# Block-wise expert dispatch beside the attention, and gate/up products from two rounded parts

## The chip, the cores and the metric

The kernel runs on one core of a Trainium2 chip. The metric is the device time of one execution in microseconds (us), from the program's start to its end; the core works alone, so it is also the slowest. The TensorE clock that was granted has two levels, 1.2 GHz (0.50 in the profile) and 2.4 GHz (1.00).

## The reference, cut to what matters

One sequence of 2048 tokens with 128 features passes four residual steps in float32:

```
x = x + attention_a(layernorm(x))     # 16 heads of 8, causal, q = k = v
x = x + ffn(layernorm(x))
x = x + attention_b(layernorm(x))     # w_qkv, all keys, w_proj, b_proj
x = x + ffn(layernorm(x))             # the same weights again

ffn(z): logits = z @ router_w.T                   # 8 experts
        top-2 of softmax(logits), weights made to sum to 1
        out = sum over experts of w_e * ((silu(z @ w_gate[e]) * (z @ w_up[e])) @ w_down[e])
```

w_gate and w_up are 8 x 128 x 512, w_down is 8 x 512 x 128. Only the two chosen experts of a token contribute.

## The kernel before, in words

**Attention (n = 0 causal, n = 1 full).** The work goes by segments: 4 blocks of 512 queries (b) times 4 groups of 4 heads (i), and in a segment by steps, one tile of 128 keys each: 160 steps in the causal attention, 256 in the full one. A step is two pairs of score products on TensorE (L1246, bf16 parts of float32), two exponentials of 128x1024 on ScalarE (L654), and four value products (L1276, float32). In the full attention VectorE takes a half of some exponentials over (the steps that `vector_steps` lists, eight passes each, L866 to L900). A hand-written order, the loop over p in `attention_products` and `attention_vector`, puts the end work of a segment (copy, turn, normalise) and of a block (layernorm, transposes, router logits) between later steps. On GpSimd the causal attention clears the later keys in each diagonal step (L500, `clear_later_keys`), and the value product waits for that.

**Routing.** Once all logits are there, `router` finds the top two experts of every token (16 tiles at a time), `token_weights` the two weights, and `slots` numbers the slots: each expert gets units of 256 slots, padded at the end. SyncE writes the normalised tokens and their 8 weights to DRAM (`token_rows`), while VectorE and TensorE (`slot_products`) build from one-hot products a table that says for every slot which token it holds.

**Units (`ffn_products`, `ffn_act`, `ffn_vector`, `move_rows`).** A unit is 256 slots of one expert. GpSimd gathers its rows by two indirect DMAs (L566). TensorE turns them (L1370, `turn_tokens`), VectorE copies the result to `zgT` (L1052), TensorE makes the gate and up products in three parts of 2, 1 and 1 chunks of 128 features (L1378, `gate_up`), ScalarE the silu (L667), VectorE the product with the up half (L1077, hT), TensorE the down product (L1386, `down`) part by part, VectorE scales it by the weights (L1088), and GpSimd scatters it with two indirect DMAs to `choice_rows` (L579). TensorE's order in a unit is: gate and up, down of part 0, the turning of the next unit's rows, down of parts 1 and 2. GpSimd's order is: gather of unit u+2, then store of unit u. Float32 products appear in the trace as two instructions each, one for each part of the stationary operand.

**The queue of SyncE** at the start, in order: rows of the first two blocks, `clear_rows` (spare rows of `qa` and `ka` set to zero, and rows of ones in `ka`, L410), `load_experts`, rows of the last two blocks.

Of the kernel before, what the change touches and what calls it, by code (L numbers as in the profile page):

```python
# [11 lines left out]
U32 = mybir.dt.uint32  # L12
I32 = mybir.dt.int32
# [17 lines left out]
NT = 2 * (MAX_UNITS + 2)  # L31
ZW = D + EXPERTS
PAD = P
FCH = FF // P
# [29 lines left out]
LOGITS_AT = (9, 12)  # L64
RSQRT_START = 1597463007.0
# [46 lines left out]

def hybrid_kernel(nc, x_in, w_qkv, w_proj, b_proj, router_w, w_gate, w_up, w_down, out):
# [5 lines left out]
    token_dram = [nc.dram_tensor(f"token_rows{n}", [N_TOK + PAD, ZW], F32).ap() for n in range(2)]  # L119

    choice_dram = [nc.dram_tensor(f"choice_rows{n}", [TOP_K * N_TOK + 2 * PAD, D], F32).ap() for n in range(2)]

    shift_dram = nc.dram_tensor("shift_rows", [GROUPS, 2, SHIFT_ROWS, 2, N_TOK], BF16).ap()
    rows_by_half = rows_dram.rearrange("s (g p j) r n -> s g j r p n", p=2, j=2)

    with ExitStack() as ctx:
        def sb(name, shape, dt=F32):
            return ctx.enter_context(nc.sbuf_tensor(name, shape, dt))

        def sem(name):  # L130
            return ctx.enter_context(nc.semaphore(name))

        x = sb("x", [P, TILES, D])
        zx = sb("zx", [P, TILES, ZW])
# [21 lines left out]
        ka = sb("ka", [P, GROUPS, 2, N_TOK], BF16)  # L156
# [36 lines left out]
        best = [sb(f"best{c}", [P, TILES]) for c in range(2)]  # L193
        pick = sb("pick", [P, TILES])
        e2 = sb("e2", [P, TILES])
        den = sb("den", [P, TILES])
        w1 = sb("w1", [P, TILES])
        w2 = sb("w2", [P, TILES])
# [3 lines left out]
        iota = sb("iota", [P, P], F16)  # L202
        iota_hi = sb("iota_hi", [P, NT])
        unit_no = sb("unit_no", [P, MAX_UNITS + 1])
        token_no = sb("token_no", [P, TOP_K * TILES, NT], F16)
        pad_row = sb("pad_row", [P, 1])
# [7 lines left out]
        slot = sb("slot", [P, TOP_K * TILES])  # L214
        slot_hi = sb("slot_hi", [P, TOP_K * TILES], mybir.dt.int32)
        slot_lo = sb("slot_lo", [P, TOP_K * TILES])
        pads = sb("pads", [P, NT])
        second = sb("second", [P, NT])
        pad_half = sb("pad_half", [P, NT])
        token = sb("token", [P, NT])  # L220
        shifted = sb("shifted", [P, NT])
        row_of = sb("row_of", [P, NT], U32)
        row_to = sb("row_to", [P, NT], U32)
        row_in = sb("row_in", [P, 2], U32)
        row_out = sb("row_out", [P, 2], U32)
        zero_rows = sb("zero_rows", [PAD, ZW])
        w_pick = sb("w_pick", [P, 2, EXPERTS])
        w_slot = sb("w_slot", [P, 2])
# [10 lines left out]

        sg = in_room([FCH, UNIT])  # L240
        hT = in_room([FCH, UNIT])
        zgT = in_room([1, UNIT])[:, 0, :]
        y = in_room([2, D])
        zg = in_room([2, ZW])
        left = in_room([TILES, EXPERTS])
        unit_of = in_room([MAX_UNITS + 1, EXPERTS])
        unit_end = in_room([MAX_UNITS + 1, EXPERTS])
        hit = in_room([TOP_K * TILES, EXPERTS]).rearrange("p (c t) e -> p c t e", c=TOP_K)
        top = in_room([TOP_K * TILES, EXPERTS]).rearrange("p (c t) e -> p c t e", c=TOP_K)
# [4 lines left out]
        lo_hit = in_room([TOP_K * TILES, P], F16)  # L254
        hi_val = in_room([TOP_K * TILES, NT], F16)
        wg = sb("wg", [P, EXPERTS, FF])
        wu = sb("wu", [P, EXPERTS, FF])
# [29 lines left out]
        s_warm = sem("table_warm")  # L287
# [3 lines left out]
        s_e2, s_e2in = sem("second_exp"), sem("second_gap")  # L291
        w_in = sem("experts_loaded")
# [1154 lines left out]
```

## Time and profile before

| | |
|---|---|
| median of 3 runs | 1118.19 us (1117.18 to 1122.16) |
| the profiled execution, its own time | 1119.04 us |
| its span, first to last instruction | 1117.3 us |
| busy: TensorE, ScalarE, VectorE, GpSimd | 962.9, 819.1, 632.7, 218.5 us |
| mean granted TensorE clock | 0.949 |

The span is 1.7 us shorter than the execution's own time, which has what lies around the first and the last instruction. Busy shares are means over stages with different limits, so the stages are read apart: the causal attention up to about 290 us, routing, 20 units up to 448, joining and the qkv products up to 513, the full attention up to 950, routing, 18 units up to 1102, and the output.

### The profile page before, as it was taken

What the parts mean: (1) busy time and instruction counts of PE and PEld (TensorE: products, weight loads), DVE (VectorE), ACT (ScalarE), POOL (GpSimd) and SP (SyncE); (2) the same over time, 40 slices, a digit from 0 to 9 for tenths busy, and PEclk for the clock granted to TensorE, in tenths of its full rate; (3) what the DMA queues carried; (4) which work ended last, traced back from release to release, by engine and by line L of the source; (5) the groups of instructions that cost most, each with busy time, mean ns of one, the idle gap of its engine ahead of it and who ended that gap; (6) DMA issues with size and microseconds to landing.
All of it is one profiled execution on the core that took longest, in us unless ns stands there. A gap on an engine that the chain in (4) does not pass through costs nothing.

```text
span 1117.3 us, 19462 instructions
## 1 busy us (share of the span) xinstructions
PE 962.9 (86%) x6799; PEld 394.1 (35%) x6799; DVE 632.7 (57%) x1603; ACT 819.1 (73%) x1020; POOL 218.5 (20%) x319
## 2 busy tenths in 40 slices
PE   3999999999539998667999999999999999359992
PEld 1232222222228887221222222222222222248882
DVE  7243012000455554376999788878887885655453
ACT  2899999999314443177999999999999999024441
POOL 2432211111116666000010000000000000026662
PEclk9999999999759999888999999999999999769997
DMA  7897000000011111377000000000000000101114
GB/s 196 136 267 197 1 1 1 1 1 1 1 51 46 48 47 44 93 188 197 12 12 9 2 9 14 10 2 1 1 1 1 1 2 1 40 20 49 45 49 132
DMA packets 57320, 53.89 MB, mean 48 GB/s; under 512 B 6823, under 2 KB 52496, under 8 KB 57072
## 3 DMA queue, kind: packets, MB, share of 16 engines
q1 hardware_dynamic: 51144, 41.14, 14.5%
q0 software_dynamic: 5056, 10.70, 3.5%
q8 instruction: 50, 0.82, 0.3%
q10 hardware_dynamic: 1040, 0.98, 0.3%
q14 instruction: 30, 0.25, 0.1%
HBM read 31.43 MB, written 21.18 MB: 47 GB/s over the span
## 4 chain that ended last, share of the span: by engine, by line
PE 53%; ACT 13%; DVE 10%; DMA 8%; issue 7%; SPq 6%; POOL 2%; POOLq 0%; DVEq 0%; ACTq 0%
PE ps L1276 21%; PE ps L1246 16%; ACT ring L654 12%; PE ps L1378 6%; PE ps L1386 3%; DMA ring<-token_rows,row_in 3%; DMA choice_rows<-ring,row_out 2%; DMA score_rows<-zT 1%; POOL ring L566 1%; PE ps L1284 1%; SPq L387 1%; SPq L333 1%; DMA score_rows<-ring 1%; PE ps L1160 1%; SPq L410 1%
## 5 line engine op out<-in xcount | busy, mean ns | idle before, releaser
L654 ACT ACTIVATE ring<-ps 128x1024 f32<-128x1024 f32 (+3 forms) x832 | 699.1, 1059 | 29.0 <-PE ps L1246 22.2
L1276 PE MATMUL ps<-ring,vs 128*32 128x512 f32 (+3 forms) x3328 | 435.9, 586 | 0.4 <-DVE zT L743 0.2
L1246 PE MATMUL ps<-qa,ka 51*128 51x512 bf16 (+4 forms) x1664 | 286.8, 377 | 35.2 <-ACT ring L654 15.7
L1246 PEld LDWEIGHTS ps<-qa,ka 51*128 51x128 bf16 (+1 forms) x1664 | 72.7, 93 | 434.1 <-ACT ring L654 407.0
L566 POOL DMA_INDIRECT ring<-token_rows,row_in x80 | 77.5, 968 | 493.6 <-DVE row_in L1023 435.1
L667 ACT ACTIVATE ring<-ps 128x256 f32<-128x256 f32 (+1 forms) x114 | 51.8, 454 | 134.0 <-PE ps L1378 134.0
L1276 PEld LDWEIGHTS ps<-ring,vs 128*32 128x32 f32 x3328 | 70.5, 108 | 117.5 <-issue 101.1
L816 DVE COPY out_room<-ps 128x512 f32<-128x512 f32 x32 | 22.0, 688 | 150.4 <-PE ps L1276 150.4
L1378 PE MATMUL ps<-ring,wg 128*128 128x256 f32 x304 | 93.8, 391 | 1.2 <-DVE ring L1052 1.2
L500 POOL TENSOR_SCALAR_AFFINE_SELECT ring<-ring 128x256 f32<-128x256 f32 x128 | 51.3, 407 | 216.2 <-ACT ring L654 214.7
L1378 PE MATMUL ps<-ring,wu 128*128 128x256 f32 x304 | 92.6, 387 | 0.0
L1386 PE MATMUL ps<-wd,ring 128*128 128x128 f32 x608 | 82.8, 279 | 3.1 <-DVE ring L1077 2.0
L1077 DVE TENSOR_TENSOR ring<-ring,ps 128x256 f32<-128x256 f32 (+1 forms) x114 | 55.0, 508 | 48.3 <-ACT ring L667 48.1
L579 POOL DMA_INDIRECT choice_rows<-ring,row_out x76 | 75.4, 992 | 29.9 <-issue 22.2
L1386 PEld LDWEIGHTS ps<-wd,ring 128*128 128x128 f32 x608 | 75.5, 191 | 11.5 <-DVE ring L1077 8.0
L866 DVE TENSOR_SCALAR temps<-ps 128x512 f32<-128x512 f32 x72 | 49.5, 687 | 51.1 <-PE ps L1246 51.1
L667 ACT ACT_TABLE_LOAD x38 | 48.8, 1283 | 27.3 <-DVE bounds L1006 26.6
L1378 PEld LDWEIGHTS ps<-ring,wu 128*128 128x128 f32 x304 | 59.4, 195 | 8.6
L1378 PEld LDWEIGHTS ps<-ring,wg 128*128 128x128 f32 x304 | 56.4, 196 | 8.5 <-issue 2.0
L900 DVE SCALAR_TENSOR_TENSOR ring<-temps 128x512 f32<-128x512 f32 x72 | 49.9, 692 | 11.1 <-DMA score_rows<-ring 3.3
L875 DVE SCALAR_TENSOR_TENSOR temps<-temps 128x512 f32<-128x512 f32 x72 | 51.0, 708 | 2.5
L890 DVE SCALAR_TENSOR_TENSOR temps<-temps 128x512 f32<-128x512 f32 x72 | 50.4, 700 | 0.0
(173 smaller groups left out, 604.1 us busy)
## 6 DMA issues: line engine op xcount, KB each, us to landing
qa<-score_rows SPq DMA_DIRECT2D x62, 96.0 KB
ka<-score_rows SPq DMA_DIRECT2D x16, 288.0 KB, 5.2
ring<-choice_rows SPq DMA_DIRECT2D x16, 256.0 KB, 4.9
score_rows<-zT SPq DMA_DIRECT2D x7, 384.0 KB, 4.5
score_rows<-ring SPq DMA_DIRECT2D x6, 384.0 KB, 5.2
token_rows<-zx SPq DMA_DIRECT2D x8, 272.0 KB, 3.6
wg<-in_L_ffn_w_gate_dram SPq DMA_DIRECT2D x8, 256.0 KB, 6.3
wu<-in_L_ffn_w_up_dram SPq DMA_DIRECT2D x8, 256.0 KB, 5.4
```

The lines of the kernel that those rows point to most:

```text
L500: pool.affine_select(out=corner, in_=corner, compare_op=ALU.is_ge, fill=0.0, base=0, pattern=[[0, 2], [1, P]], channel_multiplier=-1).then ...
L566: pool.indirect_dma_start(zg[:, j, :], None, token_dram[n], bass.IndirectOffsetOnAxis(ap=row_in[:, j:j + 1], axis=0)).then_inc(s["ga"], 16)
L579: pool.indirect_dma_start(choice_dram[n], bass.IndirectOffsetOnAxis(ap=row_out[:, j:j + 1], axis=0), y[:, j, :], None).then_inc(s["sc"], 16)
L654: act.activation(probs[pr][:, st % depth, 0:heads, 0:w], ps[:, 2 * slot:2 * slot + heads, 0:w], ACT.Exp, scale=SCALE).then_inc(s["ex"], 1)
L667: act.activation(sg[:, fs, :], ps[:, fs, 0:UNIT], ACT.Silu).then_inc(s["sl"], 1)
L875: dve.scalar_tensor_tensor(out=f, in0=y, scalar=-EXP_ROUND, in1=a, op0=ALU.add, op1=ALU.subtract).then_inc(s["ch"], 1)
L890: dve.scalar_tensor_tensor(out=a, in0=a, scalar=EXP_D, in1=v, op0=ALU.add, op1=ALU.mult).then_inc(s["ch"], 1)
L1077: dve.tensor_tensor(hT[:, fs, :], sg[:, fs, :], ps[:, fs, UNIT:2 * UNIT], ALU.mult).then_inc(s["h"], 1)
L1246: ins = pe.matmul(ps[:, 2 * slot + jj, 0:w], ka[rows, i, pr, P * t:P * (t + 1)], qa[rows, q % Q_RING, pr, BLK - w:BLK], start=True, stop=True)
L1276: ins = pe.matmul(ps[32 * h:32 * (h + 1), 6 + q % 2, BLK - w:BLK], vs[:, t, c0:c0 + 32], probs[pr][:, st % (RING0, RING1)[pr], j, 0:w], st ...
L1378: ins = pe.matmul(ps[:, f, UNIT * c:UNIT * (c + 1)], w[:, e, P * f:P * (f + 1)], zgT[:, :], start=True, stop=True)
L1386: ins = pe.matmul(ps[:, 5, D * j:D * (j + 1)], hT[:, f, P * j:P * (j + 1)], wd[:, e, f, :], start=f == 0 and j == 0, stop=f == FCH - 1, sk ...
```

## The change

Routing is done block by block inside the attention's order instead of once behind it. Every expert has a region of 2048 slots in DRAM (`slot_rows`), filled with padding rows beforehand. A block of 512 tokens is routed (`router(n, b)`), ranked on TensorE (`rank_products`), given its slots (`slots(n, b)`), and its rows, each with its weight and its target row in two fields at the front, are scattered by GpSimd (`dispatch`), eight indirect DMAs for a block. The table of slots, its one-hot products and the write of `token_rows` go. A unit's rows now lie together, so one indirect DMA of 128 pairs of rows gathers them. Only the last block is routed and dispatched behind the attention.

The gate and up weights are split on VectorE during the causal attention into an upper part, rounded to float32r, and the remainder (`split_weights`); the tokens are split likewise in `copy_tokens`. A float32 product becomes three float32r products into one accumulator. The upper weights share memory with the key rows `ka`, so they are stored to DRAM and loaded again near the end of each attention (`load_upper`), and the clearing of `ka`'s spare rows leaves the start. One of the full attention's shared exponentials (t = 8 of group 1) goes back to ScalarE in each of blocks 1 to 3.

```diff
-        if t in ((2, 5, 13) if i == 0 and b > 0 else (2, 5, 8, 11, 14)):
+        if t in ((2, 5, 13) if i == 0 and b > 0 else (2, 5, 11, 14) if i == 1 and b > 0 else (2, 5, 8, 11, 14)):
...
+SPLIT_AT = tuple(range(60, 108, 3))
+RANK_SEG = ((6, 8, 12), (4, 8, 12))
+RANK_AFTER = 5
+SECOND_AT = ((34, 66, 114), (90, 154, 218))
+WEIGHTS_AT = ((36, 68, 117), (92, 156, 220))
...
+            def fill_slots(n):
...
+                for k in range(0, last, 21):
+                    sp.dma_start(units[:, k:k + 21, :],
+                                 pad_rows[:, :, :].rearrange("p (o j) w -> p o (j w)", o=1).broadcast_to(
+                                     [P, 21, 2 * ROW])).then_inc(s_fill, 16)
...
+                        if g == NBLK - 1:
+                            fill_slots(0)
...
+                    for k in range(2 * EXPERTS):
+                        sp.wait_ge(s_upper, 2 * k + 1)
+                        sp.dma_start(upper_dram[k], temps[:, k % TEMPS, :]).then_inc(s_stored[k // 2 % 2], 16)
+                    fill_slots(1)
...
-                sp.wait_ge(s["cw"], n + 1)
-                for g in range(NBLK):
-                    ts = slice(TPB * g, TPB * (g + 1))
-                    sp.dma_start(tokens[:, ts, :], zx[:, ts, :]).then_inc(s["tw"], 16)
...
+            def load_upper(n, i):
...
+                pool.wait_ge(attn[n]["sc"], 2 * LAST[n][GROUPS * (NBLK - 1) + i] + 2)
+                for e in (2 * i, 2 * i + 1):
+                    pool.dma_start(upper[:, e, :, :], upper_dram[2 * e:2 * e + 2].rearrange("c p f -> p c f")).then_inc(
+                        u_in[i == GROUPS - 1], 16)
...
+            def dispatch(n, b, half=None):
...
+                pool.wait_ge(s["slot"], NBLK * n + b + 1)
+                pool.wait_ge(s["cw"], NBLK * n + b + 1)
+                for c in range(TOP_K) if half is None else (half,):
+                    if c:
+                        pool.wait_ge(s_copied, NBLK * n + b + 1)
+                    for t in range(TPB):
+                        source = z_second[:, t, :] if c else zx[:, TPB * b + t, :]
+                        pool.indirect_dma_start(slot_dram[n], bass.IndirectOffsetOnAxis(
+                            ap=slot_row[:, c, TPB * b + t:TPB * b + t + 1], axis=0), source, None).then_inc(s["dp"], 16)
 
             for q in range(7, len(SEGS)):
                 clear_later_keys(q)
+                if q == 8:
+                    pool.wait_ge(s_fill, 16 * 3)
+                    pool.wait_ge(ffn[0]["sc"], 16)
+                if 8 <= q < 8 + 2 * (NBLK - 2):
+                    dispatch(0, (q - 8) // 2, q % 2)
+                if q in (13, 14):
+                    dispatch(0, 2, (q - 13))
+                    load_upper(0, q - 13)
 
             def move_rows(n):
                 s = ffn[n]
-                pool.wait_ge(s["tw"], 16 * NBLK * (n + 1))
-                pool.wait_ge(s["sc"], 16)
+                dispatch(n, NBLK - 1)
+                pool.wait_ge(s["dp"], 16 * TOP_K * TILES)
 
                 def gather(unit):
...
-                    for j in range(2):
-                        pool.indirect_dma_start(zg[:, j, :], None, token_dram[n],
-                                                bass.IndirectOffsetOnAxis(ap=row_in[:, j:j + 1], axis=0)).then_inc(s["ga"], 16)
+                    pool.indirect_dma_start(zg[:, :, :].rearrange("p j w -> p (j w)"), None,
+                                            slot_dram[n].rearrange("(r j) w -> r (j w)", j=2),
+                                            bass.IndirectOffsetOnAxis(ap=at[:, 0:1], axis=0)).then_inc(s["ga"], 16)
...
             def attention_exps(n):
                 s = attn[n]
                 for st, (q, t, w) in enumerate(STEPS[n]):
+                    if st in SECOND_AT[n]:
+                        second_exp(n, SECOND_AT[n].index(st))
...
+            def split_weights(k):
...
+                dve.tensor_copy(temps[:, k % TEMPS, :].bitcast(F32R), w_in_full[:, e, c, :]).then_inc(s_upper, 1)
+                dve.wait_ge(s_upper, 2 * k + 1)
+                dve.tensor_tensor(w_lower[:, e, c, :], w_in_full[:, e, c, :], temps[:, k % TEMPS, :], ALU.subtract).then_inc(s_upper, 1)
...
+                    if n == 0 and p in SPLIT_AT:
+                        split_weights(SPLIT_AT.index(p))
+                    for b in range(NBLK - 1):
+                        if p == rank_at(n, b) + 1:
+                            slots(n, b)
+                        if p == WEIGHTS_AT[n][b]:
+                            token_weights(n, b)
...
                 def copy_tokens(u):
                     dve.wait_ge(s["tz"], u + 1)
-                    dve.tensor_copy(zgT[:, :], ps[:, 4, 0:UNIT]).then_inc(s["zc"], 1)
+                    dve.tensor_copy(zgT[:, 0, :], ps[:, 4, 0:UNIT]).then_inc(s["zh"], 1)
+                    dve.wait_ge(s["zh"], u + 1)
+                    dve.tensor_tensor(zgT[:, 1, :], ps[:, 4, 0:UNIT], zgT[:, 0, :].bitcast(F32), ALU.subtract).then_inc(s["zc"], 1)
...
                     for f in range(*FF_PARTS[k]):
-                        for c, w in enumerate((wg, wu)):
-                            ins = pe.matmul(ps[:, f, UNIT * c:UNIT * (c + 1)], w[:, e, P * f:P * (f + 1)], zgT[:, :],
-                                            start=True, stop=True)
+                        fs = slice(P * f, P * (f + 1))
+                        for c in range(2):
+                            dst = ps[:, f, UNIT * c:UNIT * (c + 1)]
+                            pe.matmul(dst, w_lower[:, e, c, fs], zgT[:, 0, :], start=True, stop=False)
+                            pe.matmul(dst, upper[:, e, c, fs], zgT[:, 1, :], start=False, stop=False)
+                            ins = pe.matmul(dst, upper[:, e, c, fs], zgT[:, 0, :], start=False, stop=True)
```

## Rows read from the trace of the kernel before

**Rows 1.** Windows by stage: length, busy of TensorE, weight load, VectorE, ScalarE, GpSimd; granted clock, DMA.

```profile
13.00:290.00 277.00, 254.98 (x2024) 68.68 (x2024) 59.77 (x218) 257.13 (x321) 56.33 (x145) 1.00 0.31 75
...
327.00:448.00 121.00, 115.66 (x680) 102.92 (x680) 58.49 (x202) 51.64 (x79) 77.40 (x79) 0.97 0.16 44
...
513.00:950.00 437.00, 426.55 (x3134) 98.20 (x3130) 358.08 (x686) 430.63 (x500) 5.60 (x4) 0.99 0.04 11
```

**Rows 2.** Groups of ScalarE by form, 513 to 950 us: busy us, mean ns.

```profile
L654 ACT ACTIVATE ring<-ps 128x1024 f32<-128x1024 f32 x430 | 416.5, 1158 | 5.5 <-PE ps L1246 5.4
L654 ACT ACTIVATE ring<-ps 128x512 f32<-128x512 f32 x70 | 52.5, 750 | 0.9 <-PE ps L1246 0.9
```

**Rows 3.** Timeline of one unit, all engines: start, duration, engine, line.

```profile
335.94 0.60 PE L1378 MATMUL ps<-ring,wg 128*128 128x256 f32 x2
...
336.44 0.60 DVE L1088 TENSOR_SCALAR ring<-ps,w_slot 128x128 f32<-128x128 f32 x2
...
337.87 0.60 ACT L667 ACTIVATE ring<-ps 128x512 f32<-128x512 f32 x1 [2.05 <-PE ps L1378]
...
338.50 0.69 DVE L1077 TENSOR_TENSOR ring<-ring,ps 128x512 f32<-128x512 f32 x1 [1.18 <-ACT ring L667]
...
339.39 1.05 PE L1386 MATMUL ps<-wd,ring 128*128 128x128 f32 x8
...
340.01 0.18 DVE L1048 TENSOR_TENSOR w_pick<-ring 128x16 f32<-128x16 f32 x1 [0.83 <-DMA ring<-token_rows,row_in]
...
340.29 0.38 PE L1370 MATMUL ps<-ident,ring 128*128 128x128 f32 x2
```

**Rows 4.** Timeline of TensorE: turning for the second and last unit of both ffns.

```profile
334.83 0.38 PE L1370 MATMUL ps<-ident,ring 128*128 128x128 f32 x2
...
443.43 0.38 PE L1370 MATMUL ps<-ident,ring 128*128 128x128 f32 x2
...
998.49 0.38 PE L1370 MATMUL ps<-ident,ring 128*128 128x128 f32 x2
...
1096.04 0.38 PE L1370 MATMUL ps<-ident,ring 128*128 128x128 f32 x2
```

**Rows 5.** Timeline of TensorE: eight router instructions with 8 moving columns each.

```profile
62.05 1.06 PE L1305 MATMUL ps<-rwT,zT 128*128 128x8 f32 x8
```

**Rows 6.** Timeline from the last logits of the full attention to the first unit.

```profile
966.93 0.29 DVE L942 TENSOR_REDUCE best<-logits 128x16 f32<-128x128 f32 x1
...
970.93 0.27 PE L1343 MATMUL ps<-mask,before 128*128 128x128 bf16 x1 [4.26 <-DVE mask L951]
...
975.55 0.19 DVE L996 TENSOR_TENSOR slot_lo<-slot,slot_hi 128x32 f32<-128x32 f32 x1
...
986.18 0.17 DVE L1023 CAST row_in<-token 128x2 uint32<-128x2 f32 x1
...
987.27 0.98 POOL L566 DMA_INDIRECT ring<-token_rows,row_in  x1 [402.96 <-DVE row_in L1023]
988.55 0.96 POOL L566 DMA_INDIRECT ring<-token_rows,row_in  x1 [0.30 <-issue]
...
991.17 0.69 PE L1370 MATMUL ps<-ident,ring 128*128 128x128 f32 x2 [7.11 <-DMA ring<-token_rows,row_in]
...
991.90 0.42 DVE L1052 COPY ring<-ps 128x256 f32<-128x256 f32 x1 [0.49 <-PE ps L1370]
...
992.46 1.22 PE L1378 MATMUL ps<-ring,wg 128*128 128x256 f32 x2 [0.60 <-DVE ring L1052]
```

**Rows 7.** DMA issues: the scatter of a unit, median us from issue to landing.

```profile
choice_rows<-ring,row_out POOLq DMA_INDIRECT x76, 2.3
```

**Rows 8.** The page: GB/s in 40 slices of 28 us.

```profile
GB/s 196 136 267 197 1 1 1 1 1 1 1 51 46 48 47 44 93 188 197 12 12 9 2 9 14 10 2 1 1 1 1 1 2 1 40 20 49 45 49 132
```

**Rows 9.** Timeline of the first stage: SyncE's rows of ones; TensorE's last product of segment 8.

```profile
44.73 9.75 SPq L410 DMA_DIRECT2D ka<-ones_bf  x2
...
120.90 0.42 PE L1276 MATMUL ps<-ring,vs 128*32 128x128 f32 x8
```

More of the change, by code:

```diff
@@ L12 @@
 U32 = mybir.dt.uint32
+F32R = mybir.dt.float32r
 I32 = mybir.dt.int32
@@ L128, in sb, with sb_shared @@
             return ctx.enter_context(nc.sbuf_tensor(name, shape, dt))
+        def sb_shared(*views):
+            tiles = []
+            for view in views[:-1]:
+                with nc.sbuf_tensor(*view) as tile:
+                    tiles.append(tile)
+            return *tiles, ctx.enter_context(nc.sbuf_tensor(*views[-1]))
         def sem(name):
@@ L192, in hybrid_kernel @@
         order = sb("order", [P, EXPERTS])
[L193 to L198, printed above, removed]
+        best = [sb(f"best{c}", [P, TPB]) for c in range(2)]
+        pick = sb("pick", [P, TPB])
+        e2 = sb("e2", [P, TPB])
+        den = sb("den", [P, TPB])
+        w1 = sb("w1", [P, TPB])
+        left = sb("left", [P, TPB, EXPERTS])
+        hit = sb("hit", [P, TOP_K, TPB, EXPERTS])
+        top = sb("top", [P, TOP_K, TPB, EXPERTS])
+        base = sb("base", [P, EXPERTS])
+        region = sb("region", [P, EXPERTS])
+        region_half = sb("region_half", [P, EXPERTS])
+        slot = sb("slot", [P, TOP_K, TPB])
+        slot_row = sb("slot_row", [P, TOP_K, TILES], U32)
         mask = sb("mask", [P, TILES, EXPERTS], BF16)
@@ L291, in hybrid_kernel @@
         s_e2, s_e2in = sem("second_exp"), sem("second_gap")
+        s_upper = sem("upper_rounded")
+        s_stored = [sem(f"upper_stored{k}") for k in range(2)]
+        u_in = [sem(f"upper_in_{part_}") for part_ in ("early", "late")]
+        s_copied = sem("second_choice_copied")
+        s_fill = sem("slot_rows_filled")
         w_in = sem("experts_loaded")
@@ L294, in hybrid_kernel @@
         ffn = [dict((k, sem(f"f{n}_{v}")) for k, v in dict(
-            ri="rows_in_copied", go="moves_begun", ro="rows_out_copied", ga="gathered", tz="unit_transposed", zc="unit_copied", gu="gate_up", sl="silu", h="hidden",
-            wp="weights_masked", ws="slot_weights", dn="down", y="weighted", sc="added").items()) for n in range(2)]
-        for k, v in dict(cw="weights_ready", mask="mask_ready", rank="ranks_ready", hot="slots_marked", tab="table_ready",
-                         unit="units_ready", row="rows_ready", tw="token_rows_written").items():
+            ri="rows_in_copied", ga="gathered", tz="unit_transposed", zc="unit_copied", zh="unit_rounded", gu="gate_up", sl="silu", h="hidden",
+wp="fields_taken", ws="fields_moved", dn="down", y="weighted", sc="added").items()) for n in range(2)]
+        for k, v in dict(cw="weights_ready", mask="mask_ready", rank="ranks_ready", slot="slots_ready", based="base_ready",
+                         unit="units_ready", row="rows_ready").items():
             ffn[0][k] = ffn[1][k] = sem(f"f_{v}")
+        for n in range(2):
+            ffn[n]["dp"] = sem(f"f{n}_dispatched")
         choices_in = [sem(f"choices_loaded{g}") for g in range(NBLK)]
@@ L599, in add_bias @@
                                        ALU.add).then_inc(s_biased, 1)
+            load_upper(0, 2)
+            load_upper(0, 3)
             move_rows(0)
             add_bias()
+            pool.wait_ge(s_fill, 16 * 6)
+            pool.wait_ge(ffn[1]["sc"], 16)
+            for b in range(NBLK - 1):
+                dispatch(1, b)
+            for i in range(GROUPS):
+                load_upper(1, i)
             move_rows(1)
@@ L948, in router @@
                         link(dve.scalar_tensor_tensor(out=left[:, :, :], in0=top[:, 0, :, :], scalar=-3e38,
-                                                      in1=logits[:, :, :], op0=ALU.mult, op1=ALU.add))
-                        cur = left
-                dve.tensor_tensor(mask[:, :, :], top[:, 0, :, :], top[:, 1, :, :], ALU.add).then_inc(s["mask"], 1)
+                                                      in1=mine, op0=ALU.mult, op1=ALU.add))
+                        cur = left[:, :, :]
@@ L967, in slots @@
[L967 to L981 removed]
+                if b:
+                    dve.wait_ge(ffn[n]["dp"], 16 * TOP_K * TPB * b)
+                elif n:
+                    dve.wait_ge(ffn[0]["dp"], 16 * TOP_K * TILES)
@@ L1027, in join_sums @@
+                dve.tensor_tensor(row_of[:, :], row_sum[:, :], unit_row[:, :], ALU.add).then_inc(s["row"], 1)
             def join_sums():
@@ L1108, in _ @@
             attention_vector(0)
-            router(0)
-            token_weights(0)
-            slots(0)
+            slots(0, NBLK - 1)
+            token_weights(0, NBLK - 1)
+            unit_table(0)
             ffn_vector(0)
@@ L1136, in _ @@
             attention_vector(1)
-            router(1)
-            token_weights(1)
-            slots(1)
+            slots(1, NBLK - 1)
+            token_weights(1, NBLK - 1)
+            unit_table(1)
             ffn_vector(1)
```

348 lines of the change are left out of this document (190 added, 158 removed).

## The prediction

> **What bounds the kernel now.** First the windows by stage, because a mean over the span mixes four kinds of work. In both attentions the reader is to see ScalarE: 257.1 of 277 us in the causal one, 430.6 of 437 us in the full one, with the clock at 1.00 and 0.99 [rows 1]. VectorE is busy for 59.8 and 358.1 us there, so work added to VectorE costs nothing as long as nobody on ScalarE's path waits for it. In the unit loops TensorE is busy 115.7 of 121 us [rows 1]. Then the timeline of one unit, to see what closes its loop, and the first and last turning of each ffn, for its period: (443.43 - 334.83)/19 = 5.72 us and (1096.04 - 998.49)/17 = 5.74 us [rows 4], 36 periods in all. Last the stretch between the last logits and the first unit, a chain of small steps on cold TensorE with little beside it: 966.93 to 992.46, 25.5 us, twice per execution [rows 6].
>
> **A unit before.** Gate and up start at 335.94 and down at 339.39: 16 instructions in 3.45 us, 0.216 each. From there 0.90 to the next turning at 340.29, and from a turning to the next gate 335.94 - 334.83 = 1.11 [rows 3, 4]. 3.45 + 0.90 + 1.11 = 5.46 us is TensorE's own loop. The mean is 0.26 to 0.28 more, and the row that shows why is VectorE's wait of 0.83 us for the gather at 340.01 [rows 3], ahead of the hT that the down products want.
>
> **The gate and up products.** Two instructions for 256 columns took 0.432 us, 0.108 us for each of four passes if that is how a float32 product is made. One-pass products of the same 256 columns then cost at least 0.108 us. They also need a stationary load each, 24 in place of 16. What a load costs when the product is short is seen in the router: eight instructions with 8 columns took 1.06 us together, at most 0.133 each, and there the product is nearly nothing [rows 5]. The down products, 128 columns in two instructions, pace at 0.90/8 = 0.112 [rows 3]. So one float32r product is 0.108 to 0.133 us. I take 0.112, since the down products are the nearest row in which load and product are about equal. Gate and up are then 24 x 0.112 = 2.69 us, 0.76 less.
>
> This is not what a unit gains, since other steps now end last. From the gate's start: half of the products 1.35; 0.20 until silu starts (337.87 against 335.94 + 8 x 0.216); 0.63 to hT, which takes 0.69; some 0.07 to down. That is 2.94 us, later than the 2.69 at which TensorE is free. Then 0.90 to the turning, 0.42 to its copy (0.38 and a gap of 0.04) [rows 3]; the copy of 0.42, the new second copy of 0.04 + 0.42, and 0.14 until the gate starts (991.90 + 0.42 to 992.46) [rows 6]. Sum 5.28 us. The second copy adds 0.46 to the loop and silu's latency 0.25, which together eat what the products give; what remains is mostly the gather's lateness, gone since GpSimd issues one gather and not two: with a pace of 1.28 us per indirect DMA (987.27, 988.55) and 2.62 to its use (988.55 to 991.17) [rows 6] rows come 1.28 us earlier. Below 5.28 there is the loop of the stores: row_out and scaling some 0.17 + 0.60 [rows 3], GpSimd's wake of 0.92 (986.18 + 0.17 to 987.27), a second issue 1.28 later [rows 6], landing 2.3 [rows 7]: 5.27. So even free products would bring no more than that. Gain: 19 x 0.44 + 17 x 0.46 = 16.2 us. The first unit of each ffn starts at the 0.50 clock; 992.46 to 998.49 is 6.03 us [rows 4, 6]. About 2.7 us of it is at the low clock; 12 products of 0.224 and 12 of 0.112 make 4.0, then 0.90: 4.9, a gain of 1.1, twice 2.2 us. For a product between 0.108 and 0.133 the period lies between 5.27 and 5.54, the gain between 6.7 and 16.5 us.
>
> **The entry.** It loses the table and keeps a quarter of the routing. Twelve linked steps of `router` take 966.93 to 970.93, 0.33 each, on 128 elements; on 32 one takes 0.19 and the same gap of 0.04 [rows 6]: 2.8 us, mask at 969.7. Rank products (eight, the first 0.27; some 0.8 together), five steps of `slots` and five of `token_weights` at 0.23 or so: weights at about 972.8. Wake 0.92, 973.7. Then comes what replaces the table: eight indirect DMAs in one queue at 1.28, the last at 982.7, landed at 985.0 [rows 6, 7]. The gather has to wait for all of them; wake 0.7, use 2.62 later, 988.3, turning to gate 1.29 and the second copy 0.46: 990.1 against 992.46. Gain 2.4 us, 4.8 for both. The unit table, silu's table load and the loads of upper weights hide behind the dispatch. Bounds: if the dispatch paced at its busy time of 0.98, 2.1 us more each; if the landing under eight outstanding scatters doubled, nothing left.
>
> **Beside the attention.** Three exponentials get their second half back: 416.5/430 - 52.5/70 = 0.22 us of ScalarE each by busy time, 0.41 by mean durations [rows 2]; 1.0 us. Six small exponentials of 128x4 lie between nothing and the 0.75 of 128x512 [rows 2]; at 0.2, 1.2 us. VectorE gets some 24 steps of 0.23 per block, 5.5 us, for three blocks in each attention; ScalarE's rings cover them, and in the full attention three shared exponentials leave VectorE. TensorE gets eight small products per block. Nothing to 16 us if all of the full attention's VectorE work were exposed; I take 2. The weight splits go to VectorE in the causal attention, which has 217 us free [rows 1]. At the start SyncE no longer issues the rows of ones, 9.75 us [rows 9]; ScalarE is rarely idle then, so I count nothing. Together +4.2 us.
>
> **Sum.** -16.2 - 2.2 - 4.8 + 4.2 = -19.0 on a span of 1117.3, 1100.0 for the profiled execution of 1119.04; the median is 0.85 below that: 1099 us.
>
> **The rivals.**
> - *Loads come on top* (the other side). A float32r product is so short that its load does not hide behind the product before it. At 0.108 + 0.108 per product, gate and up are 5.2 us, the unit 5.2 + 0.90 + 1.44 (turning, two copies) = 7.5, 36 x 1.8 = 65 us more than before, and without the 16.2: 1180. It decides from a product of 0.144 us on (24 x 0.144 + 2.34 is 5.80, and 36 x 0.08 eats the 2.8 us of the other terms). For it: no row shows a one-pass product of 256 columns. Against: in the down products both are about equal, and the pace is 0.112, not twice that [rows 3]. 0.10.
>  The Trainium skill ("TensorE: Matmul & The Clock Gate", Part 3, The mechanism) says that a stationary load overlaps with running products only when its row group differs, and here all are full height; by that rule this rival holds and the time would be its 1180. The trace disagrees: with the load's 0.11 behind each product the pace of gate and up would be 0.32, not 0.216.
> - *The unit keeps its period.* Copies, silu and stores take up all of the gain. For: three loops lie within 0.2 us of each other. Against: the gather's wait has a named row. 1118.2 - 2.2 - 4.8 + 4.2 = 1115. 0.12.
> - *The padding rows are late*, or the work beside the attention shows. 3 x 2688 rows of 1040 bytes are 8.4 MB. The slices of heavy loading moved 136 and 267 GB/s [rows 8], so 62 or 31 us. SyncE reaches them behind the last block's rows; an estimate is 95 us, since segment 8 began some 20 us ahead of its end at 121 and those rows are due in the segment before it: done at 126 or 157. GpSimd waits for that behind segment 8, which ends at 121 [rows 9]; behind it are the masks of segment 9, wanted from 121 + 8 x 1.94 = 136 on (1.94: two exponentials of 0.969) [rows 2]. At 267 GB/s nothing waits. At 136, 157 + 5.1 of dispatch - 136 less four steps of ring (7.8) leave 18 us: 1117. With the 16 us of VectorE: 1113. 0.13.
> - *It does not run in one pass.* 24 x 0.432 = 10.4, a unit of 12.7, 36 x 7.0 = 252 us more: 1099 + 16 + 252, some 1367. 0.03.
>
> **How the numbers follow.** My forecast has 0.60 and 1091 to 1110 of its own (units 1099 - 0.3 to + 9.5, entries -4 to +5, attention -4 to +6, not all at once); the 0.02 that no case holds is left for a larger gain. With the second and third rival the range 1090 to 1118 holds 0.8. A change of under 0.5%, 5.6 us, is about what a measurement of this kernel cannot tell from none. Faster than 1112.6: 0.62, and a third of the second and of the third rival, 0.70. Slower than 1123.8: 0.13. Between: 0.17.
>
> **What would show it.** Units: turnings 5.2 to 5.5 us apart, products of 0.108 to 0.12, down waiting for hT of part 0, no VectorE wait for a gather. Entry: eight scatters 1.28 apart on GpSimd, last logits to first gate 22 to 24 us. Attention: 277 and 437 us long to within 4. I am wrong if products pace above 0.13, if the clock in the unit loop leaves 1.00 since TensorE idles more, or if GpSimd's wait for the padding reaches the masks.

## The result, and the profile after

The changed kernel takes 1112.2 us (median of 5, 1110.6 to 1113.9) against 1118.19 (median of 5): a ratio of 0.9948 [0.9934, 0.9963], 0.5% faster. The forecast was 1099. The profiled execution took 1113.9 us with a span of 1112.1, 5.2 us less than the span of 1117.3 before.

Windows by stage of the changed kernel, to be read beside [rows 1]: length, busy of TensorE, weight load, VectorE, ScalarE and GpSimd, granted clock, DMA share, GB/s. The second one runs from the second turning to the last of the first ffn.

```profile
13.00:300.00 287.00, 259.57 (x2048) 69.68 (x2048) 89.64 (x323) 257.69 (x324) 85.40 (x179) 0.98 0.55 155
339.29:444.34 105.05, 102.05 (x801) 94.69 (x800) 62.24 (x209) 49.89 (x76) 55.73 (x57) 1.00 0.16 48
```

ScalarE's work in the causal attention is what it was (257.7 us against 257.1), but it needs 10 us more to do it. The timeline of TensorE, with the turnings that answer to [rows 4]:

```profile
339.29 0.38 PE L1488 MATMUL ps<-ident,ring 128*128 128x128 f32 x2
...
444.34 0.38 PE L1488 MATMUL ps<-ident,ring 128*128 128x128 f32 x2
...
997.19 0.38 PE L1488 MATMUL ps<-ident,ring 128*128 128x128 f32 x2
...
1091.70 0.38 PE L1488 MATMUL ps<-ident,ring 128*128 128x128 f32 x2
```

The mean period is 105.05/19 = 5.53 us and 94.51/17 = 5.56, against 5.72 and 5.74. The span can be cut at six marks that both traces have: the start of the last router products of each attention, the first turning and the last turning of each ffn.

| stretch | before | after | difference |
|---|---|---|---|
| start to last router products, causal | 299.62 | 309.95 | +10.33 |
| to first turning | 26.43 | 22.26 | -4.17 |
| to last turning | 117.38 | 112.13 | -5.25 |
| to last router products, full | 521.39 | 523.13 | +1.74 |
| to first turning | 26.35 | 22.27 | -4.08 |
| to last turning | 104.87 | 101.96 | -2.91 |
| to the end | 21.26 | 20.43 | -0.83 |

So everything after the causal attention gains 15.5 us, and the causal attention takes back 10.3 of it.

**Where the causal attention loses.** Windows of 20 us there, first of the kernel before, then of the changed one, with the columns of above:

```profile
60.00:80.00 20.00, 19.04 (x165) 6.03 (x164) 9.63 (x34) 18.46 (x23) 5.91 (x18) 1.00 1.05 299
140.00:160.00 20.00, 18.86 (x156) 4.64 (x148) 1.54 (x4) 19.73 (x25) 3.23 (x9) 1.00 0.01 1
```

```profile
60.00:80.00 20.00, 16.56 (x126) 5.00 (x124) 11.52 (x46) 13.36 (x17) 4.99 (x14) 0.83 0.47 155
140.00:160.00 20.00, 15.32 (x112) 3.84 (x110) 6.82 (x17) 14.58 (x20) 7.09 (x12) 0.83 0.18 67
```

ScalarE, the bound of this stage, loses 5.1 us in each window. Each has its own chain of waits. Timelines of VectorE, TensorE and ScalarE in the first (a row's bracket is the idle time ahead of it and what ended it):

```profile
63.29 0.19 DVE L1080 TENSOR_REDUCE best<-logits 128x4 f32<-128x32 f32 x1
...
65.94 0.68 DVE L936 COPY out_room<-ps 128x512 f32<-128x512 f32 x1
...
71.97 1.11 PE L1266 MATMUL ps<-ident,zx 128*128 128x128 f32 x4 [2.99 <-DVE onorm L947]
...
73.62 0.81 ACT L762 ACTIVATE ring<-ps 128x768 f32<-128x768 f32 x1 [3.52 <-PE ps L1363]
```

VectorE runs the router of block 0 from 63.29 to 66.0. Behind it in the same queue stand the eviction of segment 4, a layernorm (66.54 to 71.4) and the normalisation of segment 4. TensorE runs in order and stands at the transposes that wait for this normalisation (done at 71.9); the scores behind them are late, and ScalarE has nothing to do for 3.5 us, then again. Nothing in this chain waits long for the router; it is 2.7 us of work put ahead of an eviction, a layernorm and a normalisation that TensorE needs.

The same engines and GpSimd in the second window:

```profile
152.76 0.17 DVE L1101 COPY zx<-w 128x4 f32<-128x4 f32 x1 [13.54 <-DMA slot_rows<-z_second,slot_row]
...
154.04 0.68 DVE L936 COPY out_room<-ps 128x512 f32<-128x512 f32 x1
...
141.18 0.40 POOL L542 TENSOR_SCALAR_AFFINE_SELECT ring<-ring 128x256 f32<-128x256 f32 x1 [8.58 <-ACT ring L762]
...
150.07 0.97 POOL L626 DMA_INDIRECT slot_rows<-z_second,slot_row  x1 [0.31 <-issue]
...
154.78 1.12 PE L1403 MATMUL ps<-ident,out_room 128*128 128x128 f32 x4 [3.92 <-DVE out_room L936]
...
156.54 1.02 ACT L762 ACTIVATE ring<-ps 128x1024 f32<-128x1024 f32 x1 [3.77 <-PE ps L1363]
```

The weights of block 1 may be written only when block 0's scatters have landed. The second half of those stands in GpSimd's order behind the masks of segment 9, so its last scatter is issued at 150.07, and VectorE waits 13.5 us for it. Behind VectorE's wait stands the eviction of segment 9, behind that TensorE's turn, behind that ScalarE.

**Where a unit's time goes.** One unit of the changed kernel, to be read beside [rows 3]:

```profile
1043.30 0.38 PE L1498 MATMUL ps<-zgT,w_lower 128*128 128x256 f32 x1 [0.16 <-DVE zgT L1171]
...
1043.41 0.19 PEld L1499 LDWEIGHTS ps<-zgT,upper 128*128 128x128 f32 x1
...
1043.52 0.28 PE L1499 MATMUL ps<-zgT,upper 128*128 128x256 f32 x1
...
1045.03 1.10 ACT L775 ACTIVATE ring<-ps 128x512 f32<-128x512 f32 x2 [2.43 <-PE ps L1500]
...
1045.66 0.69 DVE L1193 TENSOR_TENSOR ring<-ring,ps 128x512 f32<-128x512 f32 x1 [1.36 <-ACT ring L775]
...
1046.13 0.28 PE L1500 MATMUL ps<-zgT,upper 128*128 128x256 f32 x1
1046.27 0.16 DVE L1165 COPY coming<-ring 128x4 f32<-128x4 f32 x1
...
1046.41 1.16 PE L1507 MATMUL ps<-wd,ring 128*128 128x128 f32 x8
...
1047.40 0.38 PE L1488 MATMUL ps<-ident,ring 128*128 128x128 f32 x2
...
1047.82 0.42 DVE L1169 CAST zgT<-ps 128x256 fp32r<-128x256 f32 x1 [0.54 <-PE ps L1488]
```

From the second product at 1043.52 to the 24th at 1046.13 there are 22 steps of 0.119 us, and the copy of the fields at 1046.27 no longer waits for a gather. The loop: 1.73 from gate to silu, 0.63 to hT, 0.69 of hT and 0.06 to down, 0.99 to the turning, 0.42 to the first copy, 0.46 to the second, 0.55 to the next gate: 5.53.

### The profile page after: what moved, and what is told of

Read it like the earlier page. It is cut to its first block, busy times and chain, and to the rows that moved or that the text cites. A ratio compares the mean times of both kernels' runs of the same rounds, so it can differ in the third digit from the quotient of the medians.

```text
span 1112.1 us, 20128 instructions
## 1 busy us (share of the span) xinstructions
PE 951.1 (86%) x7039; PEld 389.1 (35%) x7039; DVE 655.4 (59%) x1773; ACT 822.6 (74%) x1028; POOL 260.2 (23%) x366
## 4 chain that ended last, share of the span: by engine, by line
PE 63%; ACT 13%; DVE 12%; issue 5%; DMA 4%; POOL 2%; SPq 1%; ACTq 0%; POOLq 0%; DVEq 0%
PE ps L1395 24%; PE ps L1363 17%; ACT ring L762 12%; PE ps L1498 4%; PE ps L1507 4%; PE ps L1499 3%; PE ps L1500 3%; POOL slot_rows L626 2%; PE ps L1403 2%; DVE zgT L1169 1%; DVE zgT L1171 1%; DMA score_rows<-ring 1%; PE ps L1277 1%; PE ps L1488 1%; PE ps L1424 1%
## 5 line engine op out<-in xcount | busy, mean ns | idle before, releaser
L1498 PE MATMUL ps<-zgT,w_lower 128*128 128x256 f32 x304 | 91.0, 299 | 7.8 <-DVE zgT L1171 7.7
L1193 DVE TENSOR_TENSOR ring<-ring,ps 128x256 f32<-128x256 f32 (+1 forms) x114 | 57.5, 507 | 58.2 <-ACT ring L775 56.4
L1499 PE MATMUL ps<-zgT,upper 128*128 128x256 f32 x304 | 87.1, 287 | 0.0
L1500 PE MATMUL ps<-zgT,upper 128*128 128x256 f32 x304 | 86.5, 284 | 0.0
L626 POOL DMA_INDIRECT slot_rows<-zx,slot_row x32 | 34.0, 1061 | 145.8 <-DVE z_second L1103 138.0
L1498 PEld LDWEIGHTS ps<-zgT,w_lower 128*128 128x128 f32 x304 | 58.8, 193 | 15.3 <-issue 15.3
L1499 PEld LDWEIGHTS ps<-zgT,upper 128*128 128x128 f32 x304 | 59.0, 194 | 0.0
L1500 PEld LDWEIGHTS ps<-zgT,upper 128*128 128x128 f32 x304 | 58.6, 193 | 0.0
## 6 DMA issues: line engine op xcount, KB each, us to landing
slot_rows<-pad_rows SPq DMA_DIRECT2D x6, 2730.0 KB, 21.1
```

The costliest lines, as they stand in the source:

```text
L626: pool.indirect_dma_start(slot_dram[n], bass.IndirectOffsetOnAxis(ap=slot_row[:, c, TPB * b + t:TPB * b + t + 1], axis=0), source, None).t ...
L1193: dve.tensor_tensor(hT[:, fs, :], sg[:, fs, :], ps[:, fs, UNIT:2 * UNIT], ALU.mult).then_inc(s["h"], 1)
L1498: pe.matmul(dst, w_lower[:, e, c, fs], zgT[:, 0, :], start=True, stop=False)
L1499: pe.matmul(dst, upper[:, e, c, fs], zgT[:, 1, :], start=False, stop=False)
L1500: ins = pe.matmul(dst, upper[:, e, c, fs], zgT[:, 0, :], start=False, stop=True)
```

## The experiments

The first theory: the causal attention's loss is these two waits on VectorE and nothing else; a unit is a loop of waits, in which the products weigh little, and its gain came from the gather.

**The two waits, each alone and both.** The first edit moves the router of block 0, the second the weights of block 1; the third kernel has both.

```
-                    router(n, b)
+                    if n or b:
+                        router(n, b)
...
+                    if n == 0 and p == 29:
+                        router(0, 0)
```

```
-WEIGHTS_AT = ((36, 68, 117), (92, 156, 220))
+WEIGHTS_AT = ((36, 80, 117), (92, 156, 220))
```

> One part undone: the router of block 0 in the causal attention runs at step 29 on VectorE instead of step 24, after the last normalise that TensorE waits for there. Theory (the causal attention lost 10.3 us in two waits of about 5 us each, this is the first): the ScalarE gap at 63 to 72 goes, the last router product of the causal attention comes at about 305 instead of 309.95, and the time falls from 1112.2 to about 1107. Rival (the attention is slower by the traffic of the padding rows, the stores and the added exponentials, and the gap only shows it): the time stays within 1.5 us of 1112, and the gap appears elsewhere.

> One number changed: the token weights of block 1 in the causal attention are asked for at step 80 of VectorE's list instead of step 68, when the scatters of block 0 that they wait for should have landed. Theory: the 13.5 us wait on VectorE at 139 to 153 goes, with it the ScalarE gap there, and the time falls by about 5 us to about 1107. Rival one: GpSimd's own order (masks, then scatters) is late by itself, so the next wait is as long and the time stays at 1112. Rival two: the traffic of the scatters is the cause, no change.

> Both moves together: router of block 0 at step 29, token weights of block 1 at step 80. Theory: the two waits are separate and their gains add: last router product of the causal attention at about 300 to 301 (before the change it was 299.62), time about 1102. Rival: a third cause (added exponentials, padding traffic, splits on VectorE) holds part of the 10.3 us: last router product above 303, time 1105 or more.

Measured, each against the kernel before: 1109.1 us, ratio 0.9932 [0.991, 0.9954]; 1108.6 us, 0.9926 [0.9909, 0.9943]; both 1104.1 us, 0.9886 [0.9868, 0.9904]. The windows of the first, the second and the third kernel:

```profile
60.00:80.00 20.00, 19.05 (x164) 6.08 (x164) 12.59 (x49) 18.90 (x25) 5.44 (x19) 1.00 0.73 207
140.00:160.00 20.00, 15.49 (x108) 3.53 (x108) 6.98 (x17) 14.88 (x17) 3.88 (x4) 0.83 0.22 80
```

```profile
60.00:80.00 20.00, 16.19 (x146) 5.14 (x144) 12.10 (x47) 15.67 (x20) 6.34 (x22) 1.00 0.51 169
140.00:160.00 20.00, 18.87 (x152) 4.74 (x152) 6.30 (x17) 19.73 (x26) 7.26 (x13) 1.00 0.18 67
```

```profile
60.00:80.00 20.00, 19.04 (x164) 5.99 (x163) 12.80 (x47) 18.48 (x24) 6.38 (x22) 1.00 0.70 202
140.00:160.00 20.00, 18.86 (x156) 4.63 (x148) 6.30 (x17) 19.73 (x26) 7.23 (x13) 1.00 0.18 67
```

Each edit restores its own window and leaves the other as it was or nearly so. With both, the last router products of the causal attention come at 299.27:

```profile
299.27 1.84 PE L1427 MATMUL ps<-rwT,zT 128*128 128x8 f32 x8 [0.88 <-DVE zT L972]
```

That is 299.62 before the change. So the padding rows (8.4 MB more), the scatters, the splits, the stores and the added exponentials cost the causal attention nothing that this mark shows, and the rivals that blamed them fall. The router products of the four blocks divide the stage; the time from the first product of one block to that of the next, in us:

| | block 0 to 1 | block 1 to 2 | block 2 to 3 |
|---|---|---|---|
| before | 54.05 | 80.18 | 103.34 |
| changed | 59.50 | 85.62 | 102.86 |
| router later | 54.12 | 85.71 | 102.84 |
| weights later | 57.20 | 80.26 | 102.86 |
| both | 54.15 | 80.26 | 102.84 |

Each edit takes its own 5.4 us out of its own column. The second kernel's 57.20 in the first column lies ahead of its edit, and three kernels below that have neither move show 58.5 to 58.6 there: the first loss differs from execution to execution, between some 3 and 5.5 us. The medians moved 3.1, 3.7 and 8.1 us, less than the 5 and 5 expected. By time alone the first two kernels can't be told from the changed one, since the intervals of the ratios overlap; what one move is worth rests on the traces, and both together show in the time as well.

**The dispatch with float32 products.** The gate and up products of before, one copy, no splits, stores or loads of upper parts:

```
-                            pe.matmul(dst, w_lower[:, e, c, fs], zgT[:, 0, :], start=True, stop=False)
-                            pe.matmul(dst, upper[:, e, c, fs], zgT[:, 1, :], start=False, stop=False)
-                            ins = pe.matmul(dst, upper[:, e, c, fs], zgT[:, 0, :], start=False, stop=True)
+                            ins = pe.matmul(dst, w_in_full[:, e, c, fs], zgT[:, 0, :], start=True, stop=True)
```

> One half of the change alone: the dispatch beside the attention stays as it is, and the gate and up products are the single float32 product of before, with one copy of the turned tokens and without the splits of the weights, their stores and their loads. Theory (the unit gained because one gather, asked for earlier, came in time; the three one-pass products save about 0.6 us a unit and give it back in the second copy, the first down product's wait and the later turning): the period is the TensorE sum of before, 5.46, and the time about that of the changed kernel, 1109 to 1113. Rival (the one-pass products are what shortened the unit): the period is 5.72 or more, and the time 1117 or more.

1113.3 us, ratio 0.9972 [0.996, 0.9984]. The period is 5.46, from turning to turning in the timeline of TensorE:

```profile
384.88 0.38 PE L1475 MATMUL ps<-ident,ring 128*128 128x128 f32 x2
...
390.34 0.38 PE L1475 MATMUL ps<-ident,ring 128*128 128x128 f32 x2
```

The theory holds: with these chunks the three products bring a unit nothing, 5.53 against 5.46. Whether the splits cost the attention something can't be read here, since the second wait is longer in this execution (88.52 us from block 1 to 2, and the last router products at 311.53). The float32 kernel with both moves, further down, answers it: without splits it has 54.15, 80.27 and 102.84 between the blocks, and the kernel with both moves and the splits has 54.15, 80.26 and 102.84. They are free there.

**The second gather.** The gather is issued twice, the second time into an unread tile, and the waits count both:

```
+                    for to in (zg, spare):
...
-                    dve.wait_ge(s["ga"], u * 16 + 16)
+                    dve.wait_ge(s["ga"], u * 32 + 32)
```

> One suspected cost doubled in the changed kernel: each unit's gather is asked for twice, the second time into a tile that nobody reads, and the waits count both, so GpSimd again issues two gathers and two scatters a unit as before the change; the products stay as changed. Theory (the two gathers were what held the unit of before above its TensorE sum): the copy of the two fields, which stands on VectorE ahead of the last hidden parts, waits for the second gather again; by an issue of 1.28 us more and a landing of some 2.5 us it comes at about 0.6 us later than now, and the period goes from 5.53 to 5.7 to 5.9: time 1118 to 1126. Rival (asking earlier was enough, the number of gathers is free): period 5.53, time 1110 to 1114.

1119.6 us, ratio 1.0025 [1.0014, 1.0037], mean periods 5.65 and 5.69. The timeline of one unit:

```profile
389.32 0.17 DVE L1167 COPY coming<-ring 128x4 f32<-128x4 f32 x1 [0.92 <-DMA ring<-slot_rows,row_in]
```

VectorE waits for the gather as in [rows 3] (0.92 here, 0.83 there), and some 7 us return, more than the whole gain of the change (means of 5.65 and 5.69 are a little below the expected 5.7). Not all of it lies in the units: in each entry the first rows are also asked for twice, and from the last router products to the first turning it takes 23.59 and 23.47 us, 1.3 and 1.2 more than in the changed kernel. The periods make 4.6 us. By the periods, 0.12 and 0.13 of the 0.19 and 0.18 gained are lost again: going from two gathers to one is the larger part of what the units gained.

**The second copy.** Left out, with the middle product reading the upper part again:

```
-                    dve.tensor_tensor(zgT[:, 1, :], ps[:, 4, 0:UNIT], zgT[:, 0, :].bitcast(F32), ALU.subtract).then_inc(s["zc"], 1)
...
-                            pe.matmul(dst, upper[:, e, c, fs], zgT[:, 1, :], start=False, stop=False)
+                            pe.matmul(dst, upper[:, e, c, fs], zgT[:, 0, :], start=False, stop=False)
```

> One suspected cost taken away from the changed kernel: the second copy of the turned tokens (their lower part) is left out, and the product that read it reads the upper part again, so the same 24 products run in a unit; the tokens' lower part is missing from the result. Theory (the copies lie on the unit's loop): the period falls by the copy and its wait, 0.46, to about 5.07, or to the next bound, the chain of stores, at 5.15 to 5.27; time 1096 to 1103. Rival (the products or the stores already bound the unit): period above 5.45, time above 1109.

The result lacks the tokens' lower part and has the upper part's product twice; both ffns still run 20 and 18 units. 1098.4 us, ratio 0.9828 [0.9812, 0.9845], a typical period of 5.10. All 24 products are still there; a copy of 0.42 us is worth 13.8 us. So the copies lie on the loop and the products alone do not set it.

**The first part halved.** Another way to shorten the same loop:

```
-FF_PARTS = ((0, FCH - 2), (FCH - 2, FCH - 1), (FCH - 1, FCH))
+FF_PARTS = ((0, 1), (1, FCH - 1), (FCH - 1, FCH))
```

> One size changed: the four chunks of 128 hidden columns are taken as 1, 2, 1 instead of 2, 1, 1, so the first part of the gate and up products, its silu and its first down product are half as long. Theory (a unit is a loop of waits: first part of the products, silu, hidden, first down products, turning of the next tokens, two copies): the turning of the next tokens comes about 0.7 us earlier in the unit, the period falls from 5.53 until the next bound, some 5.15 to 5.30, over 36 periods 8 to 14 us: time 1098 to 1104. Rival (TensorE's products or the chain of stores and gathers bounds the unit): period stays above 5.45, time 1109 to 1113.

1103.0 us, ratio 0.9869 [0.9848, 0.989]. Most periods are 5.15; the means are 5.23 and 5.22, since a few units take 5.3 to 6.4. One unit:

```profile
392.86 0.37 PE L1498 MATMUL ps<-zgT,w_lower 128*128 128x256 f32 x1
...
395.28 1.10 ACT L775 ACTIVATE ring<-ps 128x512 f32<-128x512 f32 x2 [1.03 <-PE ps L1500]
...
395.80 0.61 PE L1507 MATMUL ps<-wd,ring 128*128 128x128 f32 x4
395.92 1.02 DVE L1193 TENSOR_TENSOR ring<-ring,ps 128x512 f32<-128x512 f32 x2 [0.49 <-ACT ring L775]
...
396.24 0.38 PE L1488 MATMUL ps<-ident,ring 128*128 128x128 f32 x2
...
396.66 1.60 PE L1507 MATMUL ps<-wd,ring 128*128 128x128 f32 x12
```

Down starts as soon as the products are issued (2.94 after the first one; nothing is waited for there), the turning 0.44 later in place of 0.99. The turning and the copies are off the loop now: the copies are done at 397.72, and the next gate starts at 398.02. What closes the loop goes through the middle part of two chunks: 2.42 from the gate to its silu, with 18 of the 24 products in it, 0.64 to hT, 0.69 of hT, 0.05 to the twelve down products, and 1.36 of these to the next gate, 5.16. (The stores close a loop of their own in about the same time; the last experiment has it.)

**The same with float32 products and both moves.** The edits of the first, second, fourth and this kernel together:

> The dispatch beside the attention with the two moves and the hidden chunks as 1, 2, 1, but the gate and up products as one float32 product with one copy and no split weights. By the rows, its TensorE loop is 3.45 of products, about 0.56 of the first down product and 1.11 from turning to the next gate, 5.12, against 5.15 measured with the split. Theory (the three one-pass products are worth nothing to the unit either way): the time is that of the same kernel with the three products within 3 us, 1091 to 1096. Rival one (the split pays once the first part is short): 1098 or more. Rival two (the splits on VectorE, their stores and loads cost something): below 1090.

1106.2 us, ratio 0.9907 [0.9891, 0.9924]. My arithmetic missed: the period is 5.60, not 5.12. One unit:

```profile
384.77 0.38 PE L1478 MATMUL ps<-ident,ring 128*128 128x128 f32 x2
...
385.03 1.60 PE L1495 MATMUL ps<-wd,ring 128*128 128x128 f32 x12
...
385.28 0.42 DVE L1162 COPY zgT<-ps 128x256 f32<-128x256 f32 x1
...
386.48 3.62 PE L1488 MATMUL ps<-zgT,w_in_full 128*128 128x256 f32 x16
...
389.93 0.61 PE L1495 MATMUL ps<-wd,ring 128*128 128x128 f32 x4
```

The copy is done at 385.70, and the gate starts at 386.48, because twelve down products now stand between the turning and the gate and TensorE runs them first. TensorE has no gap: 3.45 of gate and up, 0.45 and 1.45 of down, 0.26 of turning, 5.61. I had priced the stretch by the 1.11 of a unit with eight. So float32 products leave TensorE itself the bound, and no order of waits can help; with three one-pass products TensorE has 0.6 us less to do, which shows only when the loop of waits is shortened too. "Worth nothing either way" fell; the first rival of that expectation holds.

**All that gained.** Both moves and the chunks 1, 2, 1:

> The three edits that each gained, together: router of block 0 at step 29, token weights of block 1 at step 80, hidden chunks as 1, 2, 1. Theory: the gains lie in different stages and add, 8 and 9 us: time 1094 to 1096, period 5.15. Rival: an ffn that starts earlier, or a shorter unit, runs into something else (the store of a unit, the loads of the weights' parts): 1098 or more.

1091.6 us, ratio 0.977 [0.9754, 0.9787]: 25.5 us below the kernel before and 20.6 below the changed one, a little more than expected and than the sum of the parts (8.1 + 9.2). Against the float32 kernel with the same edits it is 14.6 us: this is what the one-pass products are worth in this arrangement.

**The turning first.** On that version, the turning goes ahead of the first down product:

```
+                        turn_tokens(u + 1)
                         pe.wait_ge(s["y"], u + 1)
                         down(u, e, 0)
-                        turn_tokens(u + 1)
```

> The best version so far (both moves, chunks as 1, 2, 1; period 5.15) with the turning of the next tokens put ahead of the first down product, so that both copies lie under all down products. Theory (the loop is then TensorE's own work, 2.83 of products, about 2.0 of down products, 0.26 of turning): period 5.05 to 5.15, time 1088 to 1092. Rival: the turning now waits for the gather on the in-order TensorE, which holds back the down products, the store and the next gather: period 5.3 or more, time above 1095.

1090.5 us, ratio 0.9759 [0.9742, 0.9775], not to be told from the version above. The period stays at 5.15, the upper end of what was expected, but not because TensorE has 5.15 us of work:

```profile
381.23 0.97 POOL L666 DMA_INDIRECT choice_rows<-ring,row_out  x1 [0.30 <-issue]
...
383.61 0.17 DVE L1206 CAST row_out<-current 128x2 uint32<-128x2 f32 x1 [0.75 <-DMA choice_rows<-ring,row_out]
383.69 0.60 DVE L1208 TENSOR_SCALAR ring<-ps,current 128x128 f32<-128x128 f32 x2
...
385.09 0.98 POOL L666 DMA_INDIRECT choice_rows<-ring,row_out  x1 [1.60 <-DVE ring L1208]
```

VectorE waits for the scatter issued last at 381.23 and goes on 2.38 later. Scaling is done 0.68 after that, GpSimd issues 0.80 later and a second time 1.28 later: 5.14. This is the loop of stores that the prediction put at 5.27. The loop through the middle part, found in the kernel with the halved first part, closes in the same time here: silu 2.40 after the gate, 0.63 to hT, 0.69, 0.05, and 1.36 of down products, 5.13. The turning is in neither loop, so its place is worth nothing. Which of the two holds the unit is open; another buffer for the store was not tried.

## Why the prediction was wrong, step by step

The mechanism was mostly the one forecast, and two terms were mis-sized: 19.0 us were forecast on the span, 5.2 came. By terms, forecast and measured: beside the attention +4.2 and +12.1 (10.33 + 1.74), units with their first ones -18.4 and -9.1, entries -4.8 and -7.3, and -0.8 at the end, which was not forecast. (The forecast cuts at the first gate and the table at the first turning; the second copy puts the gate 0.46 later behind the turning, so 0.9 goes from the entries to the units.) The entries' surplus of 2.5 us hides a part of the two misses, and that is luck.

- **"Beside the attention", the step that failed.** I wrote that "work added to VectorE costs nothing as long as nobody on ScalarE's path waits for it", and then that "ScalarE's rings cover them", and took 2 us. The condition was right, and I did not look who waits. What was needed was the list of what stands behind each added step on its in-order queue. In one place that was an eviction, a layernorm and a normalisation; in the other the wait for the scatters, which I had not counted as a wait of VectorE at all although GpSimd's masks stand ahead of them. The windows and the three kernels show some 5 us each, 10.7 together. The bound "nothing to 16 us" was in the text, but placed in the full attention. There 1.74 us were lost: from block to block 0.5, 0.5 and 1.4 us more than before (0.5 each in the kernel with both moves), about the 1.6 that the forecast had for the exponentials there, so VectorE's added work cost little in that stage.
- **The unit's period, mis-sized:** 5.28 forecast, 5.53 measured. Of the 0.25 difference, the stretch from gate to silu is 0.18 (1.73, not 1.55: a pace of 0.119 and not 0.112, and 0.22 from the first product to the second), and the way from down to turning 0.09 (0.99, not 0.90). Over 36 units that is 9 of the 9.3 us missing. That silu's latency and the second copy "eat what the products give" was right, and more so than forecast: the float32 kernel has 5.46.
- **One-pass products, loads hidden:** right. The row of weight loads has 0.19 us each, one for every product, and the pace is 0.119. By the sentence of the Trainium skill ("TensorE: Matmul & The Clock Gate", Part 3, The mechanism) that a load overlaps with running products only in another row group, read without the exception for the background weight buffer that the same section makes, these full-height loads would come on top, 0.3 a product; the trace disagrees.
- **The gather's wait gone:** right, and put back by the kernel with the second gather.
- **The entry:** a gain of 2.4 us each was forecast from the first router step to the first gate; it measured 3.6, 25.5 us before and 21.9 after. The timeline that answers to [rows 6]:

```profile
969.58 0.19 DVE L1080 TENSOR_REDUCE best<-logits 128x4 f32<-128x32 f32 x1
...
974.41 0.16 DVE L1103 TENSOR_TENSOR z_second<-w,e 128x4 f32<-128x4 f32 x1
975.37 1.02 POOL L626 DMA_INDIRECT slot_rows<-zx,slot_row  x1 [22.74 <-DVE z_second L1103]
...
984.39 0.97 POOL L626 DMA_INDIRECT slot_rows<-z_second,slot_row  x1 [0.30 <-issue]
...
991.49 0.58 PE L1498 MATMUL ps<-zgT,w_lower 128*128 128x256 f32 x1 [1.06 <-DVE zgT L1171]
```

The steps were 0.22 apart (0.23 forecast), the eight scatters 1.28 apart with no delay at landing, and the weights were ready at 974.57, 5.0 us after the first step and not 5.9.
- **The padding rows:** the rival's price did not come. GpSimd waited 0.88 us for them at 126.8, ahead of the masks and with room to spare. Each part of 2.73 MB landed in 21.1 us.
- **The weight splits:** free, as forecast; with both moves the kernels with and without them agree to 0.01 us from block to block.
- **The rivals:** loads on top and more than one pass are excluded. "The unit keeps its period" was nearer than it was given credit for: 0.18 to 0.19 us of the forecast 0.44 to 0.46 came. "The work beside the attention shows" was the right rival for the size, but it put the price at GpSimd's wait for the padding and at the full attention, and it came in the causal one.

## What to carry to other kernels

Work put on a slack engine is not priced by that engine's free time but by what stands behind it in the same in-order queue: read, for every inserted step and every wait inside it, the next two or three instructions and who waits for them. In a loop that closes over several engines, cheaper work on the busiest one shows only as far as the loop's waits allow: here the same products were worth nothing with one split of the chunks and 14.6 us with another. When a change replaces several things at once, put each back by itself; the single gather, and not the cheaper products, had brought the larger part of what the units gained.

## What the runs showed of the hardware that was not expected

A float32r product of 256 columns with its own stationary load runs every 0.119 us, although the load's row alone has 0.19 us. In the windows in which TensorE stood for 3.0 and 3.9 us at a stretch, and ScalarE with it, the mean granted clock is 0.83 where it was 1.00 before, so TensorE ran a part of them at the lower of its two levels, 1.2 GHz; it is 1.00 again in each kernel in which the gap is gone. Where the first gap was only softer, it is 0.91 in four kernels (ScalarE busy for 14.6 to 14.7 us of the 20) and 1.00 in one (15.67).
